# A top-p threshold search whose ScalarE evaluations derive their own next threshold

### Which function is being tuned?

```python
def _adj_from_feats(Xa, W1, W2, W3):
    logits = (Xa @ W1) @ W2 @ (Xa @ W3).T          # 2048 x 2048
    order = argsort(-logits, axis=1)
    vals = take_along_axis(logits, order, axis=1)
    csum = cumsum(softmax(vals, axis=1), axis=1)
    k_i = sum(csum < 0.9, axis=1) + 1              # top-p, p = 0.9
    keep the k_i largest of each row, -inf elsewhere
    return softmax(masked, axis=1)
...
for s in range(2):
    A = _adj_from_feats(Xa, W1, W2, W3)
    Xf, Xa = R @ Xf, A @ Xa
    Z = Z + (Xf @ U1s[s] + Xa @ U2s[s])
```

### Which lines change?

The bracket is halved one time fewer in each step (7 to 6 and 12 to 11), and ScalarE does one evaluation fewer (4 to 3 and 7 to 6). ScalarE keeps the inverse of the threshold, evaluates sign(e*inverse - 1) and relu(e*inverse - 1), and computes the next inverse itself with small activations. VectorE forms the target and the reciprocal. The long search gets one round more. In the second step the old y is added through TensorE with an identity matrix, ScalarE copies the sum out of PSUM, and VectorE adds only the product; the copy of the probabilities now stands before the exponential there. The GpSimd program of the search goes away.

```diff
-HALVINGS = (7, 12)
-SCALAR_HALVINGS = (4, 7)
+HALVINGS = (6, 11)
+SCALAR_HALVINGS = (3, 6)
...
-                for k in range(scalar_steps):
-                    cut = first_cut if k == 0 else of(nxt, NEG_CUT)
-                    enough, lacking = next_cut(k, all_steps)
-                    pool.wait_ge(half_passed, passes(t + 1, k + 1))
-                    chain.link(pool.tensor_tensor(of(nxt, LACK), of(nxt, SIGNS), nodes, ALU.add))
-                    chain.link(pool.tensor_tensor(of(nxt, LACK), of(nxt, LACK), half, ALU.mult))
-                    chain.link(pool.tensor_tensor(of(nxt, LACK), of(nxt, LACK), cut, ALU.mult))
-                    chain.link(pool.tensor_tensor(of(nxt, LACK), of(nxt, LACK), of(nxt, TARGET), ALU.add))
-                    pool.wait_ge(passed, passes(t + 1, k + 1))
-                    chain.link(pool.tensor_tensor(of(nxt, LACK), of(nxt, LACK), of(nxt, RELUS), ALU.subtract))
-                    pool.sem_inc(lacking_known, 1)
-                    chain.link(pool.tensor_scalar(of(nxt, LACK), of(nxt, LACK), 0.0, enough - lacking, ALU.is_le, ALU.mult))
-                    chain.link(pool.tensor_tensor(of(nxt, LACK), of(nxt, LACK), ratios[:, k + 1:k + 2], ALU.add))
-                    chain.link(pool.tensor_tensor(of(nxt, NEG_CUT), of(nxt, LACK), cut, ALU.mult))
...
-                    dve.wait_ge(product, t - 1)
-                    dve.wait_ge(y_landed, 16 * (t - 1))
-                    wait(dve, y_stored, 16 * (t - 2))
-                    dve.scalar_tensor_tensor(result, ps_a, column(inv_norm, t - 2), y_old, ALU.mult, ALU.add).then_inc(mixed, 1)
-                    dve.wait_ge(mixed, 2 * (t - 2) + 1)
-                    dve.wait_ge(x_used, t - 1)
-                    dve.tensor_tensor(result, result, ps_z, ALU.add).then_inc(mixed, 1)
+                    dve.wait_ge(product, t - 1)
+                    dve.wait_ge(z_kept, t - 1)
+                    dve.scalar_tensor_tensor(result, ps_a, column(inv_norm, t - 2), result, ALU.mult, ALU.add).then_inc(mixed, 1)
...
+                    chain.count(dve.tensor_scalar(target, of(lane, TOTAL), P_TOP, None, ALU.mult))
+                    chain.link(dve.reciprocal(of(lane, CUT), of(lane, INVERSE2 if scalar_steps % 2 else INVERSE)))
                     search(scalar_steps, scalar_steps + 1)
...
-                with dve.Fori(0, STEPS - all_steps) as k:
+                with dve.Fori(0, STEPS + 1 - all_steps) as k:
...
+                        chain.link(act.activation(of(nxt, NEG_TARGET), of(nxt, TOTAL), ACT.Copy, scale=-P_TOP))
+                        chain.count(act.activation(of(nxt, LEVEL), of(nxt, NEG_TARGET), ACT.Identity, scale=1.0 / halving(0), bias=half_nodes))
+                    act.activation(junk_act, e, ACT.Sign, scale=inverse, bias=minus_one, accum_out=of(nxt, SIGNS)).then_inc(signed, 1)
+                    act.wait_ge(signed, passes(t + 1, k + 1))
+                    act.activation(junk_act, e, ACT.Relu, scale=inverse, bias=minus_one, accum_out=of(nxt, RELUS)).then_inc(summed, 1)
+                    act.wait_ge(summed, passes(t + 1, k + 1))
+                    chain.link(act.activation(of(nxt, REACHED), of(nxt, SIGNS), ACT.Identity, scale=0.5, bias=of(nxt, RELUS)))
+                    chain.link(act.activation(of(nxt, SIDE), of(nxt, REACHED), ACT.Sign, bias=of(nxt, LEVEL)))
+                    chain.link(act.activation(of(nxt, STEP), of(nxt, SIDE), ACT.Identity, scale=0.5 / enough - 0.5 / lacking, bias=steps_up[k]))
+                    chain.link(act.activation(of(nxt, new), of(nxt, STEP), ACT.Copy, scale=inverse))
+                    if k + 1 < scalar_steps:
+                        chain.link(act.activation(of(nxt, LEVEL), of(nxt, new), ACT.Identity, scale=of(nxt, NEG_TARGET), bias=half_nodes))
...
+                if first_step:
+                    exponential()
+                    high_of_probs()
+                else:
+                    high_of_probs()
+                    exponential()
+                    if exists(t, -2):
+                        act.wait_ge(x_used, t - 1)
+                        wait(act, y_stored, 16 * (t - 2))
+                        act.activation(result, ps_z, ACT.Copy).then_inc(z_kept, 1)
...
+                    pe.wait_ge(y_landed, 16 * (t + 1))
+                    pe.matmul(ps_z, m.eye[:, :], y_old, start=True, stop=False)
```

More of the change, by code:

```diff
@@ L147, in next_cut @@
         return halving(k + 1) / halving(k), halving(k + 1)
-    return (1.0 + 1e-6) / halving(k), 1.0
+    return (1.0 + 2e-5) / halving(k), 1.0
 def tile_rows(t):
@@ L866, in diffuse @@
     wide = factors[:, 48:96]
-    first_cut, p_top, nodes, half, minus_one = (factors[:, 24 + k:25 + k] for k in range(5))
+    first_inverse, minus_one, half_nodes = (factors[:, 22 + k:23 + k] for k in range(3))
+    steps_up = [factors[:, 25 + k:26 + k] for k in range(SCALAR_HALVINGS[s])]
     scalar_steps, all_steps = SCALAR_HALVINGS[s], HALVINGS[s]
     vector_steps = all_steps - scalar_steps
-    pool_links, dve_links = 8 * scalar_steps + 2, 3 * vector_steps + (19 if first_step else 35)
-    narrow_links = 4 * (STEPS - all_steps) + 7 + SHARES + 2 * first_step
+    act_links, dve_links = 5 * scalar_steps + 1, 3 * vector_steps + (21 if first_step else 37)
+    narrow_links = 4 * (STEPS + 1 - all_steps) + 7 + SHARES + 2 * first_step
     top8, sums8, cross8 = wide[:, 0:8], wide[:, 8:16], wide[:, 16:24]
@@ L881, in of @@
         return state[:, lane, k:k + 1]
-    NEG_MAX, TOTAL, TARGET, CUT, NEG_CUT, RELUS, SIGNS, LACK, MOST = range(9)
+    NEG_MAX, TOTAL, TARGET, CUT, RELUS, SIGNS, MOST, NEG_TARGET, LEVEL, REACHED, SIDE, STEP, INVERSE, INVERSE2 = range(14)
     with ExitStack() as ctx:
@@ L892, in diffuse @@
         logits, maxed, max_chain, exp_done, searched = sem("logits"), sem("maxed"), sem("max_chain"), sem("exp_done"), sem("searched")
-        half_passed, passed, pool_chain, lacking_known = sem("half_passed"), sem("passed"), sem("pool_chain"), sem("lacking_known")
+        signed, summed, act_chain = sem("signed"), sem("summed"), sem("act_chain")
         turn_ready = sem("turn_ready")
@@ L959, in turn @@
                     else:
-                        sp.wait_ge(mixed, 2 * (t - 1))
+                        sp.wait_ge(mixed, t - 1)
                         sp.dma_start(y_out[tile_rows(t - 2), :], result).then_inc(y_stored, 16)
@@ L963, in turn @@
                     if not first_step:
-                        wait(sp, mixed, 2 * (t - 1))
+                        wait(sp, x_used, t - 1)
                         sp.dma_start(y_old, y_in[tile_rows(t - 1), :]).then_inc(y_landed, 16)
@@ L1084, in turn @@
                 if here:
-                    dve.wait_ge(searched, passes(t + 1, 0))
+                    dve.wait_ge(searched, t + 1)
+                    chain.count(dve.tensor_scalar(target, of(lane, TOTAL), P_TOP, None, ALU.mult))
+                    chain.link(dve.reciprocal(of(lane, CUT), of(lane, INVERSE2 if scalar_steps % 2 else INVERSE)))
                     search(scalar_steps, scalar_steps + 1)
@@ L1182, in narrow @@
                 chain.count(dve.tensor_scalar(w, hi, 0.0, None, ALU.add))
-                with dve.Fori(0, STEPS - all_steps) as k:
+                with dve.Fori(0, STEPS + 1 - all_steps) as k:
                     inner = Chain(dve, fallback, t * narrow_links + (k * 4 + 1))
                     inner.wait()
-                    inner.link(dve.tensor_scalar(corr, w, column(ratios, k + all_steps), None, ALU.mult))
+                    inner.link(dve.tensor_scalar(corr, w, column(ratios, k + (all_steps - 1)), None, ALU.mult))
                     inner.link(dve.scalar_tensor_tensor(junk_dve, e, corr, e, ALU.is_gt, ALU.mult, accum_out=below))
@@ L1190, in narrow @@
                     assert inner.n == 4
-                chain.n += 4 * (STEPS - all_steps)
+                chain.n += 4 * (STEPS + 1 - all_steps)
                 chain.wait()
@@ L1241, in prepare @@
                     dve.memset(ratios[:, k:k + 1], halving(k))
-                for constant, value in ((p_top, P_TOP), (nodes, float(N)), (half, 0.5), (minus_one, -1.0)):
-                    dve.memset(constant, value)
-                dve.memset(first_cut, -halving(0)).then_inc(ready, 1)
+                for k in range(scalar_steps):
+                    enough, lacking = next_cut(k, all_steps)
+                    dve.memset(steps_up[k], 0.5 / enough + 0.5 / lacking)
+                dve.memset(half_nodes, N / 2.0)
+                dve.memset(minus_one, -1.0)
+                dve.memset(first_inverse, 1.0 / halving(0)).then_inc(ready, 1)
                 dve.memset(flags, 0.0).then_inc(ready, 1)
@@ L1277, in evaluate @@
                         return
-                    cut = first_cut if k == 0 else of(nxt, NEG_CUT)
+                    chain = Chain(act, act_chain, (t + 1) * act_links + (5 * k + 2 if k else 0))
+                    old, new = (INVERSE, INVERSE2) if k % 2 == 0 else (INVERSE2, INVERSE)
```

(28 more changed lines are left out.)

### What does the profiler show before the change?

How to read it: one execution, slowest core, us unless ns; L and a number is a source line. 1 busy time by engine, 2 the same in 40 slices (tenths; PEclk the granted TensorE clock), 3 DMA queues, 4 the chain that set the end, 5 groups by cost and what they waited for, 6 DMA issues and landing times. The chain is left out here.

```text
span 2771.7 us, 31329 instructions
## 1 busy us (share of the span) xinstructions
PE 1889.1 (68%) x8619; PEld 787.3 (28%) x8619; DVE 1685.2 (61%) x2653; ACT 1416.5 (51%) x1462; POOL 833.9 (30%) x1631
## 2 busy tenths in 40 slices
PE   4969999976549999988234554425634520998989
PEld 2532222222314444433011221202211210443434
DVE  3149999923567787773466775787757737514410
ACT  2437777721577777761666566536666314522200
POOL 0001111120154555530345554525545213001100
PEclk9979999988769999999566776766866765999999
DMA  5320010021213333333311211202112141512111
GB/s 205 121 73 0 31 31 1 0 72 61 69 24 72 80 89 71 79 73 90 140 28 32 44 28 35 48 4 51 29 35 42 31 159 61 242 44 60 29 31 38
DMA packets 253327, 169.98 MB, mean 61 GB/s; under 512 B 205032, under 2 KB 212072, under 8 KB 249000
## 3 DMA queue, kind: packets, MB, share of 16 engines
q1 hardware_dynamic: 252944, 168.41, 21.7%
q10 hardware_dynamic: 288, 0.52, 0.1%
HBM read 87.05 MB, written 30.47 MB: 42 GB/s over the span
## 5 line engine op out<-in xcount | busy, mean ns | idle before, releaser
L169 PE MATMUL banks<-arena 128*128 128x512 f16 (+1 forms) x2496 | 561.3, 387 | 211.6 <-DMA arena<-arena 181.9
L1284 ACT ACTIVATE scratch<-arena,stats 128x2048 int8<-128x2048 f32 x144 | 288.2, 2002 | 394.7 <-POOLq L1014 394.7
L169 PEld LDWEIGHTS banks<-arena 128*128 128x128 f16 x2496 | 243.1, 102 | 544.5 <-issue 177.8
L545 DVE SCALAR_TENSOR_TENSOR arena<-arena,scratch 128x1024 f32<-128x1024 f32 x256 | 312.8, 1284 | 37.7 <-ACT arena L522 37.7
L522 ACT ACTIVATE arena<-arena,scratch 128x1024 f32<-128x1024 f32 x256 | 273.1, 1138 | 94.0 <-PE banks L594 83.8
L1333 PE MATMUL banks<-arena,qk_weight 64*128 64x512 f32 x128 | 59.8, 1083 | 348.5 <-ACT arena L1295 339.2
L1286 ACT ACTIVATE scratch<-arena,stats 128x2048 int8<-128x2048 f32 x144 | 288.3, 2002 | 4.6
L588 PE MATMUL banks<-arena,scratch 128*64 128x512 f32 x1024 | 239.9, 608 | 33.2 <-DVE arena L545 26.5
L1059 DVE SCALAR_TENSOR_TENSOR scratch<-arena,stats 128x2048 int8<-128x2048 f32 x32 | 75.2, 2351 | 306.5 <-POOLq L1016 306.5
L1003 POOL TENSOR_TENSOR stats<-stats,norm 128x1 f32<-128x1 f32 x176 | 117.6, 668 | 393.4 <-ACT scratch L1284 393.4
L1341 PE MATMUL banks<-arena 128*128 128x512 f16 x1024 | 226.5, 379 | 0.0
(11 more groups left out here) (272 smaller groups left out, 3042.7 us busy)
## 6 DMA issues: line engine op xcount, KB each, us to landing
arena<-in_adj_t SPq DMA_DIRECT2D x16, 1024.0 KB, 4.8
arena<-in_adj SPq DMA_DIRECT2D x16, 1024.0 KB, 7.4
arena<-u_rows SPq DMA_DIRECT2D x4, 2048.0 KB, 9.7
x_rows<-arena SPq DMA_DIRECT2D x8, 1024.0 KB, 4.3
y_rows<-arena SPq DMA_DIRECT2D x32, 256.0 KB, 2.2
arena<-x_rows SPq DMA_DIRECT2D x2, 4096.0 KB, 18.1
arena<-in_x SPq DMA_DIRECT2D x4, 1024.0 KB, 14.3
arena<-in_x SPq DMA_DIRECT2D x1, 4096.0 KB, 16.5
```

Of the source, the lines that this page charges most:

```text
L169: last = pe.matmul(out, left(a, k), right(b, k), start=first and n == 0, stop=final and n == len(terms) - 1)
L545: dve.scalar_tensor_tensor(w, w, d_at(m.dst_floor, t, quad * 4 + q), m.adj_t[:, t, half * HALF:(half + 1) * HALF], ALU.max, ALU.mult).then ...
L1284: act.activation(junk_act, e, ACT.Sign, bias=cut, accum_out=of(nxt, SIGNS)).then_inc(half_passed, 1)
```

### What were the times without the change?

| | us |
|---|---|
| time, median of 3 (2773.83 to 2776.58) | 2775.62 |
| the profiled execution, its own time | 2773.78 |
| its span | 2771.7 |
| TensorE busy | 1889.1 |
| VectorE busy | 1685.2 |
| ScalarE busy | 1416.5 |
| GpSimd busy | 833.9 |
| one ScalarE pass over 128x2048 (L1284 or L1286) | 2.00 |
| one VectorE pass over 128x2048 (L1059) | 2.35 |

### Faster or slower?

The kernel now needs 2.2% less time.

The changed kernel takes 2712.85 us (median of four runs, 2712.48 to 2714.19) beside 2775.55 us for the kernel before: a ratio of 0.9776, 95% interval 0.9759 to 0.9793. It is faster by 62.7 us. The prediction had 2605 us.

A forecast was written before the change was run, and what follows sets the result against it. The prediction took the second step's ScalarE-GpSimd loop as the limit, with VectorE setting the turn after the change. It summed 2775.6 - 176 (second step) - 10 (first step) + 17 (long search) to about 2605 us, range 2560 to 2850.

The forecast's parts named there:

- The turn of the second step: Second step: the turn falls from 53.07 to 42 us, set by VectorE, with ScalarE at some 39 to 41 us.
- the small operations: ScalarE, per evaluation: five dependent one-column operations, estimated at 0.22 to 0.35 us each, 1.1 to 1.75 us together.
- The number of turns: Second step: 11 us per turn saved over 16 turns, 176 us.
- the known search: Long search that already ran once: eleven rounds of 3.57 us, none hidden by idle VectorE time, 17 us lost.
- The central case: Whole kernel: 2775.6 - 176 - 10 + 17, about 2605 us; faster was given 0.69.
- the way to a slower end: Wider window sends more tiles to the long search, some 56 us each in the second step; slower was given 0.28.
- The first step: First step: TensorE and ScalarE form a loop of 31 us per turn; 0 to 10 us saved in all.
- with their own tails: First step: ScalarE still has two evaluations in the TensorE loop, now with its own tails; 0 to 10 us saved.

### Why was the prediction right in direction and wrong in size?

The main cause of the measured outcome is the loop of ScalarE and GpSimd in the second diffusion step. It set the turn (the time from one tile to the next) at 52.8 us, and both parts of the change that act on it are shown by runs. With one ScalarE evaluation fewer in the second step of the otherwise old kernel the turn was 47.2 us; with ScalarE's own thresholds and the old number of evaluations 48.4 us; with both 42.3 us. Over the 15 turns between the first and last tile that step became 134 us shorter, and 76 us were given back elsewhere, which leaves 59 us of the span and 62.7 us of the time.

**The turn of the second step was right, for another reason.** It was forecast at 42 us and measured at 42.05 to 42.5 us. The forecast let VectorE set it, with 42 us, and gave ScalarE 39 to 41 us; that the two numbers agree is in part luck. The trace shows VectorE idle for 3.87 us of the turn and ScalarE for 0.19 us. Two prices on ScalarE were at or above the upper end: the small operations took 1.72 us per evaluation (forecast 1.1 to 1.75), and each pass got longer, 2.09 us and not 2.00, since its scale is now a column. That alone is 0.18 us per evaluation. With the y sum put back on VectorE (2695.6 us) the turn fell further, to 41.7 to 42.2 us, so VectorE was not the limit.

**The number of turns was wrong.** 16 turns of 11 us were counted, 176 us. There are 15 intervals between 16 tiles. Without the known search they took 52.7 us on average before (not the 53.07 read from one turn) and 42.4 us after: 10.2 us each, 154 us in all (134 + 20). That is 22 us of the miss.

**The central case left out a long search; this is the largest part of the miss.** The prediction named this as the way to a slower end and priced a search at 56 us, but its sum let only the one known tile search. (It also said that four such searches cancel the gain; by its own numbers, 2605 us and 56 us each, three do.) With the window twice as wide one more tile of step 1 had more than eight candidates. Its search took 55.6 us, and it came in the last tile, with no other tile to overlap it; the stretch behind that tile grew by 59.5 us. That the window is the cause is shown from both sides: with 12 halvings and the new threshold arithmetic the search of the last tile was gone (2744.2 us, with the longer turn); with 11 halvings and the old arithmetic on GpSimd it was there (2744.1 us, with the shorter turn). The first step's wider window brought no search at all. The search that both kernels run cost 55.4 us more than a normal turn after and 35.8 before: 20 us lost, forecast 17; its rounds are 12, where the forecast had counted eleven and left out the round that the change adds.

**The first step came out on the wrong side.** 0 to 10 us were to be saved, of which the sum took all 10; 16.3 us were lost. The forecast saw a loop of TensorE's last product, ScalarE's first two evaluations, two small copies that release TensorE, and 60 matmuls. That loop sets the turn after the change, where ScalarE waits some 6.3 us or more for the product in every turn. In the kernel before it did not: there ScalarE, held up by GpSimd's thresholds, came to the product 1.1 us after its end. What failed is the step that the evaluations "with their own tails" would cost no more in that loop. The small operations of the second evaluation now stand in ScalarE's order ahead of the two copies, while GpSimd's ran beside and behind them. From ScalarE's copy of the product to the release it takes 18.5 us and not 16.7. TensorE's idle stretch grew from about 2.0 to 3.0 us, and in most turns the granted clock fell behind it (0.69 on average over the next 3.4 us of the turn read): the 60 matmuls took 14.81 us and not 13.12. Turns became 33.4 us, or 31.8 us where the clock held, after 30.9. Moving only the two copies ahead of the second evaluation took the waits of TensorE for them from 37.3 to 0.9 us in all and the kernel to 2668.5 us, 44 us less. That shows the loop, idle stretch and clock together; how the 41 us split between the release and the clock was not run by itself.

The terms in one line, in us: the forecast sum of -169 (-176, -10 and +17) became -59 by +59.5 (last tile), +26 (step 0: +16 and not -10), +22 (turns) and +3 (the known search), with -1 between the steps.

Of ScalarE's price list: in the Trainium skill, ScalarE: Activation LUTs, the section "What ACT_TABLE_LOAD costs" states that an activation with immediate scale and bias has a fixed part of 186 ns and that each [128,1] pointer operand adds about 93 ns. The trace agrees: the one-column operation without a pointer (L1256) took 0.20 us, those with one 0.29, the one with two (L1267) 0.39, and the big passes went from 2.00 to 2.09 us with the second pointer. By that rule alone the chain of five would be about 1.5 us, an estimate from that page (four operations of 0.28 us and one of 0.37); the trace has 1.72 us, since each operation also waits for the one before it: 0.02 to 0.04 us lie between the end of one and the start of the next.

### What carries over to other kernels?

When a chain of small operations moves from a side engine into the main engine's order, price it at every place where that order releases somebody else, not only in the loop that it is meant to shorten; here the same move gained 4.4 us per turn in one step and went with a turn longer by 1 to 2.5 us in the other, until two copies were moved ahead of it. A coarser search that relies on a data-dependent fallback should be priced with the fallback in the sum, one per tile that may need it, and with its worst place, the last tile, where nothing overlaps it. Count the intervals of a pipeline, not the tiles, and take the turn from many turns.

### What was not expected of the hardware?

A scale given as a column and not as a number cost ScalarE 0.09 us in a large and in a small activation alike (2.00 to 2.09 us, 0.20 to 0.29 us). In the first step of the kernel before, TensorE's idle stretches of 2.03 to 2.21 us left the granted clock at full in five of six turns; in the changed kernel those of 2.98 to 3.06 us were followed by a lowered one in seven of eleven, 1.7 us on the next 60 matmuls. The length alone does not decide it: the clock fell once after 2.21 us and held four times after some 3 us. Where it fell, one extra microsecond of waiting went with some two and a half in the turn (30.9 to 33.4 us).
